# A product over 16 rows, done over 128 rows filled up with zeros, in the gated-linear stages

### Which function is being tuned?

```python
scores = softmax(x_flat @ gate_w.T)              # 8 experts
w = scores * in_topk                             # the best 2 stay
gu = jnp.einsum('nh,eih->nei', x_flat, experts_gate_up)
g, u = (gu[..., :I], gu[..., I:])                # I = 176
h = silu(g) * u
expert_out = jnp.einsum('nei,ehi->neh', h, experts_down)
out = jnp.einsum('neh,ne->nh', expert_out, w)
shared = silu(x @ shared_gate_w.T) * (x @ shared_up_w.T) @ shared_down_w.T   # 352 rows
out = out + sigmoid(x @ shared_expert_gate_w.T) * shared
```

### What was edited?

The table of the spread product gets 128 rows in place of 16, of which the last 112 are zero, and its other operand `wT` gets 128 rows too. For this the weights before the transposes (`gw`) lie in a 128-column buffer that GpSimd fills with zeros once, before the first gated-linear stage; the buffer is half of `xn`, which that stage does not use. The transposes and ScalarE's copy behind them make 128 rows in place of 16. The table that is loaded has 128 x 1408 elements in place of 16 x 1408.

```diff
 def sw_gates_turn_pe(pe, p, g):
     for j in range(TG):
-        ins = pe.transpose(p.bk[6][0:2 * E, j * P:(j + 1) * P], f32(p.gw[:, j, :]), p.ident)
+        ins = pe.transpose(p.bk[6][:, j * P:(j + 1) * P], f32(p.gw[:, j, :]), p.ident)
 def sw_gates_act(act, p, g):
-    act.activation(p.wT[:], p.bk[6][0:2 * E, :], ACT.Copy).then_inc(p.wt_d.sem, 1)
+    act.activation(p.wT[:], p.bk[6][:], ACT.Copy).then_inc(p.wt_d.sem, 1)
 def sw_gates_dve(dve, p, g, par):
+    dve.wait_ge(p.gw_zero.sem, p.gw_zero.at(1))
-    "wd": ([P, DOWN], F32), "gw": ([P, TG, 2 * E], F32R), "wT": ([2 * E, W], F32R), ...
+    "wd": ([P, DOWN], F32), "wT": ([P, W], F32R), ...
-    w.update(sel_e=t.w1l[0:2 * E, 0:NRC * P], sel_raw=t.sa[0:2 * E, 0:NRC * P])
+    w.update(sel_e=t.w1l[:, 0:NRC * P], sel_raw=t.sa[:, 0:NRC * P], gw=t.xn[:, 1].bitcast(F32R))
                 elif phase == "swiglu":
+                    if phase not in p.phases[:n]:
+                        pool.memset(p.xn[:, 1], 0.0).then_inc(p.gw_zero.sem, 1)
                     sw_pool(pool, p, p.phases[n - 1] == "moe")
-    spread = (np.arange(NRC * P)[None] // I1 == np.arange(2 * E)[:, None] % E).astype(np.float32)
+    spread = np.zeros((P, NRC * P), np.float32)
+    spread[0:2 * E] = np.arange(NRC * P) // I1 == np.arange(2 * E)[:, None] % E
```

More of the change, by code:

```diff
@@ L2112 @@
 ONCE = ["const", "tail0", "wrouter", "wts", "wcopy", "wlast", "wshift", "wpe", "wsw", "gab", "gaw", "gar", "atw", "phase_end", "stored",
-        "pe_passed", "dve_passed", "pool_passed", "sel_r"]
+        "pe_passed", "dve_passed", "pool_passed", "sel_r", "gw_zero"]
 NW = 2 * NQ + 2 * H
@@ L2155 @@
     "wgh": ([P, ROWS], F32R), "wgl": ([P, ROWS], F32R), "wuh": ([P, ROWS], F32R), "wul": ([P, ROWS], F32R),
-    "wd": ([P, DOWN], F32), "gw": ([P, TG, 2 * E], F32R), "wT": ([2 * E, W], F32R), "wr1_f": ([P, NL], F32), "wr1h": ([P, NL], F32R), "wr1l": ([P, NL], F32R),
+    "wd": ([P, DOWN], F32), "wT": ([P, W], F32R), "wr1_f": ([P, NL], F32), "wr1h": ([P, NL], F32R), "wr1l": ([P, NL], F32R),
     "ga_w": ([P, NW], F32), "ga_last": ([P, NW], F32), "ga_ln_w": ([P, 2], F32), "ga_ln_b": ([P, P], F32),
```

### What did one profiled run look like?

One profiled execution on the slowest core, in us unless ns is written; L12 is line 12 of the kernel. 1 busy time (PEld: TensorE's weight loads), 2 busy tenths in 40 slices (PEclk: granted clock), 3 DMA queues, 4 the chain that ended last, 5 costly groups with the idle time before them and its releaser, 6 DMA issues.

```text
span 2131.4 us, 36931 instructions
## 1 busy us (share of the span) xinstructions
PE 1835.1 (86%) x10156; PEld 1309.6 (61%) x10157; DVE 1246.7 (58%) x3919; ACT 699.0 (33%) x1295; POOL 584.8 (27%) x946
## 2 busy tenths in 40 slices
PE   3759994999643899299999969999999997999998
PEld 2548991555442799177777745555555554777776
DVE  3546884555545588466666554665665553565653
ACT  1115551222110555122322214444444442232231
POOL 2643765555267367512211010000000000000000
PEclk9659996898855899699999969999999999999999
DMA  5111212000011121200000000000000000000001
GB/s 198 40 45 51 59 50 84 23 20 20 0 37 52 51 61 48 61 11 14 16 10 10 1 1 1 1 0 0 0 0 0 0 1 1 1 0 0 0 1 40
DMA packets 61816, 53.69 MB, mean 25 GB/s; under 512 B 8596, under 2 KB 55061, under 8 KB 61350
## 3 DMA queue, kind: packets, MB, share of 16 engines
q1 hardware_dynamic: 52102, 33.83, 5.2%
q0 software_dynamic: 8192, 16.79, 2.7%
q10 hardware_dynamic: 1440, 2.10, 0.3%
HBM read 31.19 MB, written 21.50 MB: 25 GB/s over the span
## 4 chain that ended last, share of the span: by engine, by line
PE 70%; POOL 9%; DVE 8%; issue 7%; DMA 2%; SPq 1%; ACT 1%; POOLq 1%; DVEq 1%; ACTq 0%
PE bk L1021 11%; PE bk L1717 10%; PE bk L582 6%; PE bk L988 5%; PE bk L990 5%; PE bk L989 5%; POOL xs L368 4%; PE bk L999 4%; PE bk L1705 3%; PE bk L575 3%; PE bk L1692 2%; PE bk L1643 2%; PE bk L564 2%; PE bk L566 2%; PE bk L565 2%
## 5 line engine op out<-in xcount | busy, mean ns | idle before, releaser
L112 POOL TENSOR_TENSOR sb_ln_ve<-sb_ln_mv,sb_eps 128x2 f32<-128x2 f32 (+1 forms) x48 | 9.4, 195 | 1024.4 <-DVE sb_ln_mv L104 1024.4
L1077 ACT ACTIVATE sb_sb_<-bk 128x512 f32<-128x512 f32 x224 | 133.8, 598 | 431.2 <-PE bk L990 429.6
L1971 DVE TENSOR_REDUCE sb_sc<-bk 128x2 f32<-128x512 f32 x256 | 164.6, 687 | 159.0 <-PE bk L1692 154.8
L1021 PE MATMUL bk<-sb_wd,sb_sc 128*128 128x128 f32 (+1 forms) x1792 | 254.4, 286 | 0.0
L1021 PEld LDWEIGHTS bk<-sb_wd,sb_sc 128*128 128x128 f32 (+1 forms) x1792 | 221.2, 192 | 46.4 <-issue 42.1
L1717 PE MATMUL bk<-sb_sa,sb_sb_ 128*32 128x256 f32 x1024 | 249.0, 387 | 0.7 <-ACT sb_sc L1866 0.7
L1135 DVE TENSOR_TENSOR sb_sb_<-sb_sb_,bk 128x512 f32<-128x512 f32 x176 | 121.0, 688 | 185.1 <-PE bk L999 184.8
L1879 ACT ACTIVATE sb_sa<-bk 128x512 f32<-128x512 f32 x256 | 151.1, 597 | 185.9 <-PE bk L1705 185.8
L1138 DVE TENSOR_TENSOR sb_sc<-sb_sb_,bk 128x512 f32<-128x512 f32 x224 | 153.8, 687 | 52.9 <-PE bk L990 46.8
L582 PE MATMUL bk<-sb_w2c,sb_sb_ 128*128 x1152 | 152.2, 275 | 0.0
L368 POOL DMA_INDIRECT xs<-sb_xn,sb_send_row x128 | 128.7, 1006 | 79.2 <-DVE sb_send_row L357 42.9
(11 more groups left out here) (294 smaller groups left out, 3618.5 us busy)
## 6 DMA issues: line engine op xcount, KB each, us to landing
sb_sc<-xs SPq DMA_DIRECT2D x144, 64.0 KB, 1.9
ys<-sb_sc SPq DMA_DIRECT2D x36, 256.0 KB, 2.3
xs<-sb_xn,sb_send_row POOLq DMA_INDIRECT x128, 2.2
out<-sb_X SPq DMA_DIRECT2D x1, 2048.0 KB, 8.7
sb_sa<-w SPq DMA_DIRECT2D x1, 1792.0 KB, 14.1
sb_sc<-w SPq DMA_DIRECT2D x1, 1792.0 KB, 17.7
sb_sa<-w_gu SPq DMA_DIRECT2D x1, 1760.0 KB, 6.8
xs<-sb_zeros SPq DMA_DIRECT2D x24, 64.0 KB, 1.6
```

What stands on the lines that cost most here:

```text
L1021: ins = pe.matmul(bank[:, j * P:(j + 1) * P], p.hT[0:m, c % HRING, j * P:(j + 1) * P], p.wd[0:m, c * D:(c + 1) * D], start=(c in (0, NRC) ...
L1077: act.activation(p.sg[0:m, c % 2, :], p.bk[c % 2][0:m, :], ACT.Silu).then_inc(p.silu_d.sem, 1)
L1971: dve.tensor_reduce(p.at_m[:, t, :].rearrange("p (q r) -> p q r", r=HQ)[:, q:q + 2, pair % HQ], p.bk[SEARCH_BANKS[f % 3]][:].rearrange("p ...
```

### How long did it take before?

| what | value |
|---|---|
| time, median of 3 | 2145.08 us (2135.38 to 2160.7) |
| the profiled execution | 2133.16 us, span 2131.4 us |
| TensorE products, busy | 1835.1 us (86%) |
| TensorE weight loads, busy | 1309.6 us (61%) |
| 1900 to 2000 us: TensorE busy; VectorE busy; granted clock | 100.00 us; 59.39 us; 1.00 |
| share of TensorE in the chain of waits that ended last | 70% |
| VectorE, busy | 1246.7 us (58%) |
| ScalarE, busy | 699.0 us (33%) |
| GpSimd, busy | 584.8 us (27%) |

### Faster or slower?

The edit saved 3.8% of the run time.

| what | before | after |
|---|---|---|
| time, median of 4 runs each | 2140.23 us (2134.9 to 2160.7) | 2062.44 us (2059.22 to 2063.44) |
| the profiled execution | 2133.16 us, span 2131.4 us | 2063.28 us, span 2061.5 us |
| TensorE products, busy | 1835.1 us | 1764.8 us |
| TensorE weight loads, busy | 1309.6 us | 1324.1 us |
| VectorE, busy | 1246.7 us | 1245.9 us |

The ratio is 0.9617, with a 95% interval of 0.955 to 0.9684: faster by 3.8%. By the medians that is 77.8 us; between the two profiled executions it is 69.9 us of span. Thirteen further runs of the kernel before, made beside the experiments, have a median of 2138.67 us and go from 2132.85 to 2159.7 us: the six in which TensorE's mean granted clock (1.00 is full speed) was 0.900 or more have spans of 2131.1 to 2132.4 us, the others of 2136.9 to 2157.8 us.

The account below looks back on a forecast made before the run. TensorE was taken to set the pace in both gated-linear stages. 2145 less 69 us for the spread products plus 5 us of allowances gave about 2081 us, without allowances 2076; 2079 us was taken, range 2062 to 2104.

Parts of the forecast that it names:

- TensorE bounds the two gated-linear stages: Both gated-linear stages: TensorE sets the pace, busy 100 of 100 us in a late-stage stretch, VectorE 59.39 us.
- weight loads that could not be drawn ahead: Around the 16-row spread product: loads unhidden on both sides, after 0.36 and 0.24 us; 0.39 us saved with 128 rows.
- 176 x 0.39 = 69 us: Both gated-linear stages: 176 spread products, each 0.39 us cheaper with 128 rows, 69 us less in all.
- the rival to no gain: Spread product: its wait for VectorE's multiply holds loads back, gaps stay, about 2149 us; chances same 0.06, slower 0.02.
- 2145 - 69 + 5: Whole kernel: time before, less the spread products' saving, plus allowances for added work; about 2081 us.
- The main part is the start value: Whole kernel: the 2145 us taken as the time before the change, from which the saving was subtracted.
- the allowances of 5 us: Added work: 3 us for table load and zero fill, 2 us for wider transposes and VectorE's routing bursts.

### Why the prediction had the right cause and too small a gain

The main cause, as measured: the spread product over 16 rows cost TensorE 0.62 us in a chunk, and over 128 rows it costs 0.23 to 0.26 us. With nothing but that product put back to 16 rows in the changed kernel, the time was 2138.83 us, that of the kernel before (ratio 0.9991, interval 0.996 to 1.0022). There are 176 of these products, on the engine that sets the pace.

- Right: TensorE bounds the two gated-linear stages. It is busy for 100 of 100 us after as before in the late stage, while VectorE went from 59.39 to 66.87 us there. No new wait appeared when TensorE's chunks became shorter.
- Right: the cost was in weight loads that could not be drawn ahead, on both sides of the product, worked out as 0.39 us from a chunk with a spread product beside one without. Measured: chunks of 2.50 and 2.53 us in place of 2.90, and two stages that are 66.9 us shorter together, where 176 x 0.39 = 69 us was forecast; with the clock of their first 19 us made equal it is 69.7 us (an estimate). That the two profiled spans differ by 69.9 us is closer than the parts are, and in part chance: the attention and the start, where TensorE's products did not change, gave 3.0 us of it. The runs with other row counts say what lies behind the cost: 64 rows took as long as 16 (2132.69 us in one run, a chunk of 2.92 us), 96 rows nearly as little as 128 (2065.97 us), and a second 16-row product behind the first added only 0.24 us to a chunk. So it is neither the number of filled rows nor the small product as such, but the change between two forms and back. The Trainium skill, TensorEngine Tiling (Array Packing), section Key Properties, says that changing the tiling mode drains TensorE; in the section Available Configurations it lists 128, 64 and 32 rows as modes. No trace here names a mode. The runs agree with the rule if products of 16 and of 64 rows run in other modes than their neighbours, since both lose the overlap on both sides (0.36 and 0.24 to 0.25 us of idle load time), and products of 96 rows in the mode of 128.
- Right: the rival to no gain was held unlikely. It was that the product's wait for VectorE's multiply holds the loads back, at 2149 us; the wait is still in the changed kernel, and the loads hide, and with 16 rows put back behind the same wait the gaps return.
- Wrong in size, and the step that failed: the sum "2145 - 69 + 5", which with and without the 5 us gave 2081 and 2076, and from which 2079 us was taken. 2062.44 us was measured, 17 us less and at the very lower end of the range (2062 to 2104); the gain was 77.8 us by the medians where 66 us was forecast. The main part is the start value, 12 of the 17 us: 0.39 us was read in an execution of 2133.16 us, and taken off a median of 2145.08 us of three runs that spread over 25 us. Thirteen further runs have a median of 2138.67 us. 2133.16 - 69 is 2064, and the profiled execution after took 2063.28.
- Probably too large as well: the allowances of 5 us for the larger table, the zero fill, the wider transposes and VectorE's bursts, of which 3 us were left in the 2079 and make 3 more of the 17 us. All of the change but the row count, run alone, cost 0.16 us by the medians; the interval (0.4% down, 0.2% up) is too wide to size it better, and 3 us lie inside it. In the traces the load of the table fills a wait for gathered rows: 3.67 us of that wait before, 0.68 us after, and a start 0.60 us later in the run with 16 rows. The four wider transposes take 0.36 us from start to start, as before.
- What stays open: the gain by the medians (77.8 us) is larger than that between the profiled executions (69.9 us). The clock that TensorE was granted as a stage began is a part of it. The changed kernel with 16 rows put back was traced in an execution of 2139.32 us: its two gated-linear stages took 333.04 and 331.83 us, against 295.90 and 296.17 with 128 rows, 72.8 us in all. Their first 19 us had 0.53 and 0.64 of the clock, as the lines below show (third figure from the end; the early stage first), against 0.71 and 0.69 with 128 rows. By the missing shares that is 4.4 us (an estimate), and it leaves 68.4 us, again about 176 x 0.39. The eight timed runs with 96 or 128 rows lie between 2059.22 and 2066.64 us, while thirteen runs of the kernel before spread over 27 us. Whether the change also makes the clock steadier was not tried.

```profile
900.84:919.84 19.00, 17.14 (x45) 11.24 (x46) 8.81 (x36) 4.60 (x8) 3.46 (x4) 0.53 0.07 18
1792.41:1811.41 19.00, 17.18 (x53) 11.38 (x54) 8.68 (x33) 4.60 (x8) 0.00 (x0) 0.64 0.00 1
```

### What carries over to other kernels?

A TensorE product that fills few rows, between products that fill the array, should be costed over the whole stretch around it, here from the first gate product of one chunk to that of the next, and beside a stretch without it: its own row showed about 0.5 us, not far from the 0.4 us of its neighbours, and hid that it cost 0.62 us against their 0.23. A shorter stretch misses part of it, since the down products behind it took 0.10 us longer too (0.91 us from their start to the next gate product, against 0.81 after the change). Filling the operands up with zero rows to the form of the neighbours (96 rows did here nearly as well as 128) took about 0.39 us off each; products of few rows that stand next to each other share the price. And a sum should start from the time of the execution that its rows come from.

### What did the runs show of the hardware that was not expected?

- For this product the line lies between 64 and 96 rows: the chunk lasts 2.92 us with 64 rows in the product, and the loads stand as with 16; with 96 rows the loads hide as with 128.
- The price belongs to the change and the return, not to each product. With one 16-row product they cost 0.39 us over the product's own 0.23; with two in a row a chunk took 3.14 us, which is 0.86 us over the 2.28 us of a chunk without, or 0.40 us over two products of 0.23 us.
- TensorE's clock did not rise at the same point of the late stage in each execution, though the work ahead of it was the same: the first 19 us had 0.91 granted in the profiled execution before and 0.69 after. That took about 4.2 us of the gain out of that pair, an estimate from the difference of these shares times 19 us (31.03 us in the late stage, 35.86 in the early one). In the six traced kernels the first 19 us of a gated-linear stage had 0.50 to 0.91 with 16 or 64 rows in the product and 0.69 to 0.72 with 96 or 128.
